# A gated cross-attention and feed-forward block: reordered row sums, split transposes of x, identities made by VectorE

## What was changed

The row sums of a turn's tile 0 come ahead of the low parts of o for groups 2 and 3. Tile 3 is not folded by GpSimd: VectorE sums its whole row, between x_low of block 2 and x_low of block 3. TensorE makes the first two of the sixteen products of the queries (six matmuls) ahead of the transposes of the last block of x. The identities and the band are made by VectorE from an index row, which goes to DRAM and comes back as a column. In the first chunk Wo's high and low parts come ahead of exp and maxima of tile 2, and several neighbours swap places.

```diff
@@ sync
             load_x(0)
+            sp.wait_ge(iota_made, 8)
+            sp.dma_start(iota_dram.rearrange("p o -> o p"), iota[0:1, :P]).then_inc(iota_out, 16)
             sp.dma_start(swk[:], by_block(wk)).then_inc(wk_in, 16)
+            sp.wait_ge(iota_out, 16)
+            sp.dma_start(part[:, 0:1], iota_dram).then_inc(part_in, 16)
             for b in range(B):
                 sp.dma_start(sctx[:, b, :], ctx[b]).then_inc(ctx_in, 16)
...
@@ gpsimd
-            nc.gpsimd.memset(ident[:], 0.0).then_inc(zero_made, 1)
-            nc.gpsimd.memset(identb[:], 0.0).then_inc(zero_made, 1)
-            pool.wait_ge(zero_made, 2)
-            for eye in (ident, identb):
-                nc.gpsimd.affine_select(out=eye[:], in_=eye[:], compare_op=ALU.not_equal, fill=1.0, base=0,
-                                        pattern=[[-1, P]], channel_multiplier=1).then_inc(const_made, 1)
...
                 for j in range(1, 4):
-                    fold(c, j)
+                    if j < 3:
+                        fold(c, j)
                     p_low(c, j - 1)
                     normalise(c, j)
@@ tensor, turn
                 project(c - 1, 3)
-                transpose_x(c + 1, 2, DB)
-                queries(c + 1)
+                transpose_x(c + 1, 2, 3)
+                queries(c + 1, 0, 2)
+                transpose_x(c + 1, 3, DB)
+                queries(c + 1, 2)
@@ tensor, first chunk
             scores(0, 6)
+            scores(0, 7)
             value_images(0)
-            scores(0, 7)
             queries(1)
@@ scalar, first chunk
-            exps(0, 2)
-            p_high(0, 1)
             for kb in range(DB):
                 act.wait_ge(set_mm, 22 + kb)
                 nc_a.activation(WoT_hi[:, kb, :], work[:, (1 + kb) % 4, :], ACT.Copy).then_inc(set_hi, 1)
+            exps(0, 2)
+            p_high(0, 1)
             x_high(1, 0, DB)
+            exps(0, 3)
+            value_images(0)
+            p_high(0, 2)
             for b in range(1, B):
                 value_high(b)
-            value_images(0)
-            p_high(0, 2)
-            exps(0, 3)
-            q_high(1, 0)
-            q_high(1, 1)
+            for m in range(DB):
+                q_high(1, m)
             p_high(0, 3)
-            q_high(1, 2)
-            q_high(1, 3)
@@ vector
+            v.memset(iota[:, 0:1], 0.0).then_inc(iota_made, 1)
+            for n in range(7):
+                dve.wait_ge(iota_made, n + 1)
+                v.tensor_scalar(iota[:, 2 ** n:2 ** (n + 1)], iota[:, :2 ** n], float(2 ** n), None,
+                                ALU.add).then_inc(iota_made, 1)
...
+            dve.wait_ge(part_in, 16)
+            v.tensor_scalar(ident[:], iota[:, :P], part[:, 0:1], None, ALU.is_equal).then_inc(const_made, 1)
+            v.tensor_scalar(identb[:], iota[:, :P], part[:, 0:1], None, ALU.is_equal).then_inc(const_made, 1)
...
@@ vector, turn
                 softmax(c, 2)
+                sums(c, 0)
                 o_low(c - 1, 2)
                 o_low(c - 1, 3)
-                sums(c, 0)
...
                 residual(c - 1, 3)
-                x_low(c + 1, 2, DB)
-                sums(c, 3)
+                x_low(c + 1, 2, 3)
+                whole_sums(c, 3)
+                x_low(c + 1, 3, DB)
@@ vector, first chunk
-            softmax(0, 4)
-            softmax(0, 5)
             for kb in range(DB):
                 dve.wait_ge(set_hi, 5 + kb)
                 v.tensor_tensor(WoT_lo[:, kb, :], work[:, (1 + kb) % 4, :], WoT_hi[:, kb, :].bitcast(f32),
                                 ALU.subtract).then_inc(set_ev, 1)
+            softmax(0, 4)
+            softmax(0, 5)
             x_low(1, 0, DB)
             sums(0, 2)
...
```

More of the change, by code:

```diff
@@ L108, in build @@
         (ident, identb, bq_sb, gates, wsc, sd, stat2, rstd2, gm, gmr, scl, hmax,
-         newt, ve2, wam, fixed, vm, ones77, bk_sb, small_end) = place(
+         newt, ve2, wam, fixed, vm, ones77, part, bk_sb, small_end) = place(
             base,
@@ L120, in build @@
             ("newt", [P, 2, CH * 4], f32), ("ve2", [P, CH * 4], f32),
-            ("wam", [P, 3, 2], f32), ("fixed", [P, 3, 4], f32), ("vm", [P, 8], f32), ("ones77", [KEYS, P], f32),
+            ("wam", [P, 3, 2], f32), ("fixed", [P, 3, 4], f32), ("vm", [P, 8], f32), ("ones77", [KEYS, P], f32), ("part", [P, 2], f32),
             ("bk_sb", [P, DB], f32))
@@ L168, in build @@
             ("bv_sb", [KEYS, D], f32), ("band", [KEYS, BANDW], fp16))
+        iota, _ = place(w_at, ("iota", [P, 2 * 2 * P], f32))
         assert set_end <= att_at + 4 * I + I
@@ L193, in build @@
         score = stack.enter_context(nc.psum_tensor("score", [P, 4, 512], f32))
+        iota_dram = nc.dram_tensor("iota_dram", [P, 1], f32, kind="Internal").ap()
         kc_dram = nc.dram_tensor("kc_dram", [P, 2, DB, B * KEYS], f32, kind="Internal").ap()
@@ L205, in build @@
         wk_in, wv_in, wq_in, wo_in, ctx_in = map(sem, ("wk_in", "wv_in", "wq_in", "wo_in", "ctx_in"))
-        small_in, mask_in, const_made, zero_made = map(sem, ("small_in", "mask_in", "const_made", "zero_made"))
+        small_in, mask_in, const_made, ones_made, iota_made, iota_out, part_in = map(
+            sem, ("small_in", "mask_in", "const_made", "ones_made", "iota_made", "iota_out", "part_in"))
         set_mm, set_hi, set_ev, gates_made = map(sem, ("set_mm", "set_hi", "set_ev", "gates_made"))
@@ L314, in _ @@
             load_x(0)
+            sp.wait_ge(iota_made, 8)
+            with nc.allow_non_contiguous_dma(reason="one index to a partition"):
+                sp.dma_start(iota_dram.rearrange("p o -> o p"), iota[0:1, :P]).then_inc(iota_out, 16)
             sp.dma_start(swk[:], by_block(wk)).then_inc(wk_in, 16)
+            sp.wait_ge(iota_out, 16)
+            with nc.allow_non_contiguous_dma(reason="one index to a partition"):
+                sp.dma_start(part[:, 0:1], iota_dram).then_inc(part_in, 16)
             for b in range(B):
@@ L320, in _ @@
                          mask.rearrange("a b (c p j) k -> p (a b c) (j k)", p=P, j=4)).then_inc(mask_in, 16)
+            sp.wait_ge(band_made, 1)
             sp.dma_start(swv[:], by_block(wv)).then_inc(wv_in, 16)
@@ L488, in _ @@
             scale1(0)
[L489 to L493, removed]
+            nc.gpsimd.memset(ones77[:], 1.0).then_inc(ones_made, 1)
             for padded in (Ph, Pl):
@@ L587, in transposed @@
                     last.then_inc(set_mm, 1)
-            pe.wait_ge(const_made, 2)
+            pe.wait_ge(const_made, 1)
             pe.wait_ge(wk_in, 16)
@@ L639, in value_bound @@
                 psum = take()[:, :B]
-                pe.wait_ge(const_made, 3)
+                pe.wait_ge(ones_made, 1)
                 pe.wait_ge(v_top, B)
@@ L659, in transpose_x, with queries @@
                     last.then_inc(xt_mm, 1)
-            def queries(c):
-                for m in range(DB):
-                    if c == 1:
+            def queries(c, first=0, last=DB * DB):
+                for n in range(first, last):
+                    m, kb = n // DB, n % DB
+                    if c == 1 and kb == 0:
                         pe.wait_ge(v_imaged, m + 1)
[L665 to L671, removed]
+                    if m == 0:
+                        pe.wait_ge(xt_lo, 4 * c + kb + 1)
+                    ms = slice(m * P, (m + 1) * P)
+                    made = three(work[:, m, :], WqT_hi[:, kb, ms], WqT_lo[:, kb, ms],
+                                 xnT_hi[:, kb, :], xnT_lo[:, kb, :], kb == 0, kb == DB - 1)
+                    if kb == DB - 1:
+                        made.then_inc(q_mm, 1)
             def scores(c, half):
                 j, hh = half // 2, half % 2
-                if half < 2:
-                    pe.wait_ge(q_lo, 4 * c + 2 * half + 2)
+                if half in (0, 1):
+                    pe.wait_ge(q_lo, DB * c + 2 * half + 2)
                 if half == 0:
@@ L701, in values @@
                         pe.wait_ge(pt_lo_in[n], 32 * c + 32)
-                pe.wait_ge(q_lo, 4 * c + 6 + 2 * half)
+                pe.wait_ge(q_lo, DB * (c + 1) + 2 * half + 2)
                 products((2 * half, 2 * half + 1), work, slice(0, TOK), slice(0, TOK))
@@ L853, in _ @@
             pe.wait_ge(b2_step, 5)
-            pe.wait_ge(const_made, 4)
+            pe.wait_ge(const_made, 3)
             pe.wait_ge(h_made, IB * CH)
@@ L1182, in plain @@
                 v.tensor_copy(out, psum).then_inc(set_ev, 1)
+            v.memset(iota[:, 0:1], 0.0).then_inc(iota_made, 1)
[3 more added lines that the diff above has]
+                                ALU.add).then_inc(iota_made, 1)
+            for n in range(7, 9):
+                dve.wait_ge(iota_made, n + 1)
+                v.tensor_scalar(iota[:, 2 ** n:2 ** (n + 1)], iota[:, :2 ** n], float(2 ** n), None,
+                                ALU.add).then_inc(iota_made, 1)
+            dve.wait_ge(part_in, 16)
```

(11 more changed lines are left out.)

## The program it belongs to

```
x   = x + tanh(g_xattn) * (softmax(LN(x) Wq' + bq) K' / sqrt(32), masked) V Wo' + bo)   # x: 4 x 2048 x 512
x   = x + tanh(g_ffn)   * down( silu(gate(q8(LN(x)))) * up(q8(LN(x))) )                # I = 1408
# K and V come from ctx (4 x 77 x 512), 16 heads of 32; softmax runs over 77 keys
# q8: values rounded to 8 bits with one scale for the whole tensor; weights with one scale a row
```

## Where the time went without the edit

| what | before |
| --- | --- |
| median of 3 runs | 1234.65 us (1232.94 to 1234.81) |
| profiled execution, its time | 1233.55 us |
| span of its profile | 1231.7 us |
| TensorE busy in the span | 1136.5 us (92%) |
| VectorE, ScalarE, GpSimd busy in the span | 901.6, 714.6, 560.7 us |
| one turn, values to values (397.6 to 439.0 us): TensorE, VectorE, ScalarE, GpSimd busy | 39.61, 31.03, 30.19, 32.13 us |
| start of three matmuls against Wq (423.98 us) to the start of the next three (424.67 us) | 0.69 us |
| GpSimd's fold of one tile; VectorE's sum of the folded tile; VectorE's sum of a whole tile (last turn) | 1.53; 0.80; 1.43 us |
| first work of GpSimd after its opening memsets (identity) | 12.91 us |
| landing of the 1 MB of Wk after its issue at 1.18 us | 9.2 us |

### Its profile

The page is one execution under the profiler, slowest core; times in us unless marked ns, Lnnn a source line. Parts: engine busy times, 40 slices in busy tenths (PEclk is TensorE's granted clock), DMA queues, the critical chain, the costliest instruction groups (busy, mean ns, idle before and its releaser), DMA issues. The chain is left out here.

```text
span 1231.7 us, 17514 instructions
## 1 busy us (share of the span) xinstructions
PE 1136.5 (92%) x6467; PEld 714.4 (58%) x6467; DVE 901.6 (73%) x1308; ACT 714.6 (58%) x1150; POOL 560.7 (46%) x433
## 2 busy tenths in 40 slices
PE   5968999999998999999999968999999999799997
PEld 4656777677766776776777643434444444344443
DVE  2665777777776777777767847989898998666663
ACT  4556777777777777777667343454433433555551
POOL 3246887788778877887788630000000000022222
PEclk9988999999999999999999988999999999899999
DMA  8024655665556556645553354878576521499997
GB/s 303 32 50 128 128 116 143 178 128 117 144 152 138 129 143 153 134 114 147 128 119 65 88 156 127 291 220 294 199 254 237 132 64 35 186 310 312 313 258 106
DMA packets 248669, 199.26 MB, mean 162 GB/s; under 512 B 225671, under 2 KB 226183, under 8 KB 237064
## 3 DMA queue, kind: packets, MB, share of 16 engines
q1 hardware_dynamic: 242344, 181.36, 51.5%
q0 software_dynamic: 4608, 16.78, 7.5%
q10 hardware_dynamic: 1632, 0.01, 0.1%
HBM read 79.10 MB, written 64.88 MB: 117 GB/s over the span
## 5 line engine op out<-in xcount | busy, mean ns | idle before, releaser
L831 PE MATMUL work<-xqT,W_T 128*128 128x512 bf16 x1024 | 234.8, 381 | 5.9 <-DVE hs L1488 5.1
L831 PEld LDWEIGHTS work<-xqT,W_T 128*128 128x128 bf16 x1024 | 97.0, 98 | 136.3 <-DVE hs L1488 14.3
L514 POOL TENSOR_TENSOR Pl<-Pr,Ph 128x1232 f16<-128x1232 f32 x64 | 156.8, 2450 | 20.1 <-ACT Ph L930 20.1
L1132 ACT ACTIVATE sil<-work,wsc 128x512 f32<-128x512 f32 x128 | 87.7, 686 | 123.4 <-PE work L831 122.1
L864 PE MATMUL work<-Wd_T,hq 128*128 128x512 bf16 x704 | 153.6, 382 | 3.9 <-DVE hq L1543 3.9
L552 POOL PARTITION_ALL_REDUCE gmr<-gm x1 | 0.4, 354 | 325.7 <-DVE gm L1521 325.7
L507 POOL TENSOR_TENSOR Pr<-Pr,r 128x1232 f32<-128x1232 f32 x64 | 144.1, 2252 | 5.0
L500 POOL TENSOR_TENSOR fd<-Pr 128x624 f32<-128x624 f32 x60 | 92.3, 1538 | 90.6 <-ACT Pr L922 90.6
L864 PEld LDWEIGHTS work<-Wd_T,hq 128*128 128x128 bf16 x704 | 69.0, 98 | 88.8 <-issue 6.8
L1488 DVE SCALAR_TENSOR_TENSOR hs<-work,wsc,sil 128x512 f32<-128x512 f32 x128 | 95.4, 747 | 32.4 <-ACT sil L1132 32.3
L930 ACT ACTIVATE Ph<-Pr 128x1232 f16<-128x1232 f32 x64 | 78.8, 1231 | 58.7 <-POOL Pr L507 57.4
(11 more groups left out here) (183 smaller groups left out, 2396.8 us busy)
## 6 DMA issues: line engine op xcount, KB each, us to landing
h_dram<-hs SPq DMA_DIRECT2D x20, 1408.0 KB, 8.4
hl<-h_dram SPq DMA_DIRECT2D x15, 1408.0 KB, 12.2
xs<-in_x SPq DMA_DIRECT2D x16, 1024.0 KB, 5.0
out_x<-xs SPq DMA_DIRECT2D x16, 1024.0 KB, 5.0
x<-out_x SPq DMA_DIRECT2D x16, 1024.0 KB, 10.8
out_x<-y POOLq DMA_DIRECT2D x16, 512.0 KB, 12.5
out_x<-y_more POOLq DMA_DIRECT2D x16, 512.0 KB, 12.2
hl_more<-h_dram SPq DMA_DIRECT2D x5, 1408.0 KB, 11.0
```

The lines of the kernel that those rows point to most:

```text
L514: nc.gpsimd.tensor_tensor(by_head(Pl[:, n, :H * KEYS], KEYS), by_head(Pr[:, j, :]), by_head(Ph[:, n, :H * KEYS], KEYS), ALU.subtract).then ...
L831: last = nc.tensor.matmul(psum, W_T[:, k, kb, it * P:(it + 1) * P], xqT[:, half, kb, :], start=(kb == 0), stop=(kb == DB - 1))
```

## On the chip

The kernel needs nearly the same time, 0.33% more.

The changed kernel takes 1237.97 us (median of 9 runs, 1234.88 to 1238.95), the kernel before 1233.81 us beside it (9 runs, 1231.46 to 1235.07). The ratio is 1.0033, with a 95% interval of 1.0021 to 1.0044: slower by about 4 us.

The account below looks back on a forecast made before the run. The prediction took the turns to be bound by a loop through x's transposes, x_high, p_high and GpSimd's p_low of tile 2, tile 3 and the DMA. +7 us in turns and -3.5 us in setup gave 1238 us, 8 in 10 between 1226 and 1246.

Parts of the forecast that it names:

- two terms that were too large: Whole kernel: about 7 us lost over 14 turns, and 3.5 us given back by the setup.
- GpSimd is freed, but its p_low of tile 2 cannot start before p_high: Turns: GpSimd drops a 1.53 us fold, but p_high, behind x_high of block 3, ends only 0.2 us before p_low starts.
- p_low of tile 2 comes about 0.6 us later: Turns: 1.4 us of matmuls replace a 0.59 us wait, delaying p_low about 0.6 us; a turn loses 0.3 to 0.7 us.
- forecast 0.8: Turns: x_high of block 3 and p_high of tile 2 come about 0.8 us later.
- the second slack: Turns: p_high of tile 2 ends only 0.2 us before GpSimd's p_low of tile 2 starts.
- The queries wait nearly a microsecond for x_low behind the whole sum: Turns: VectorE's whole sum, 1.43 us and the inverse, precedes x_low of block 3; queries wait nearly a microsecond.
- The setup gives 3.5 us back: Setup: an earlier identity and a shorter wait for Wo's low parts offset 3.5 us of the turns' loss.
- the 2 us that the identity was to give: Setup: the index column arrives behind Wk at about 10.4 us, so TensorE starts some 2 us earlier.
- 1 to 2 us were to stay won: Setup: of the 9.3 us wait for Wo's low parts; exp and images behind it are held in their turn.
- +7 - 3.5: Whole kernel: turns' loss of about 7 us less the setup's 3.5 us, giving about 1238 us.
- The way to the other side, at 1218 us: GpSimd's earlier sums reach the landing, 25.0 us of turn waits halve, setup keeps 4 us; chance of faster 0.30.

Follow-up runs that it names:

- the split alone: Kernel before, with TensorE's first six query matmuls put ahead of the transposes of x's block 3 in the turns: ratio 1.0017, 1235.94 us.

## Looking back

### Why the prediction was right: the loop through p_high, and two terms that were too large

The forecast was 1238 us, with 1226 to 1246 as the range; 1237.97 us came. The mechanism was right; that the sum fell so near is luck, since two of its terms were too large in opposite ways. The main cause is the one that it named. In a turn the values of a chunk wait for all of its probabilities, and these wait for a chain: x's last transposes, x_high of block 3, p_high of tile 2 behind it on ScalarE, GpSimd's p_low of tile 2, and tile 3 behind that. The change puts six query matmuls ahead of the last transposes and so moves the whole chain back: p_low of tile 2 starts about 0.25 us later after the start of the values, and the twelve turns whose last DMA is not late are 0.24 us longer in the mean. With the change as it was but p_high of tile 2 put ahead of x_high of block 3, the kernel took 1228.85 us, 0.44% less than before instead of 0.33% more, and the values' wait in the turns went from 11.3 us to 0.3 us (15.6 and 4.5 us in all, less 4.3 and 4.2 us in the last turn). With the split put back to the old order, and the rest of the change kept, it took 1229.6 us, a ratio of 0.9960. With the split alone added to the kernel before, the ratio was 1.0017 (1.0007 to 1.0027), a loss.

Point by point:

- **GpSimd is freed, but its p_low of tile 2 cannot start before p_high: right.** GpSimd ended tile 2's normalise 24.88 us after the values instead of 26.6 us and then stood idle 3.43 us. Its idle time ahead of all p_low went from 20.1 to 75.4 us.
- **p_low of tile 2 comes about 0.6 us later: the size was off.** It came about 0.25 us later (28.32 us after the values against 28.06). The chain from the transposes was moved by the expected kind of amount (x_high of block 3 by 0.62 us, forecast 0.8). But before the change GpSimd itself held p_high and p_low of tile 2, with its normalise of tile 2 and its fold of tile 3. The timeline of the kernel before (start us, duration us, engine, line, operands):

```profile
422.03 2.25 POOL L507 TENSOR_TENSOR Pr<-Pr,r 128x1232 f32<-128x1232 f32 x1
424.24 1.55 POOL L500 TENSOR_TENSOR fd<-Pr 128x624 f32<-128x624 f32 x1
425.73 2.45 POOL L514 TENSOR_TENSOR Pl<-Pr,Ph 128x1232 f16<-128x1232 f32 x1
```

The normalise ended at 424.28 us and p_high started at 424.31 us, 0.23 us after the end of x_high; p_low started as the fold ended, 0.19 us after the end of p_high. The forecast had counted the second slack and missed the first: it took p_high to wait for x_high alone. In the kernel after, p_high starts at the end of x_high and p_low 0.08 us after p_high. So the loop costs about 14 x 0.25 = 3.5 us and not 7 us. That is the term that was mis-sized.
- **The queries wait nearly a microsecond for x_low behind the whole sum: right, 1.06 us a turn, but it is not what makes the kernel slower.** VectorE's sum of tile 3's whole row now stands ahead of x_low of block 3. With that x_low put first the wait fell from 14.9 to 10.0 us in all, the values' wait grew from 15.6 to 18.4 us, and the time fell by no more than the noise (ratio 1.0022, 1.0009 to 1.0035, against 1.0033). And with p_high ahead the kernel was faster than before with all 14.9 us of that wait in place. TensorE waits there instead of waiting for the probabilities.
- **The setup gives 3.5 us back: too large.** The setup is the identities made by VectorE and the new order of the first chunk. Of the 2 us that the identity was to give, 0.6 us came: the column did arrive behind Wk, but Wk itself landed at 12.3 us instead of 10.4 us, since its issue now waited for the index row (4.50 us instead of 1.18 us). Over the eight profiles TensorE starts at 12.05 to 12.89 us with the setup and at 13.50 to 13.94 us without it. Of the 9.3 us at Wo's low parts, of which 1 to 2 us were to stay won, 6.1 went, but a new wait of 5.4 us for the images of V came in. ScalarE makes them behind exp of tile 3, as forecast; the timeline of the kernel after:

```profile
85.95 1.23 ACT L926 ACTIVATE Pr<-Pr 128x1232 f32<-128x1232 f32 x1 [5.18 <-DVE Pr L1259]
87.09 1.67 ACT L1043 ACTIVATE Vb<-work 128x448 f16<-128x448 f32 x4
```

From the start of the last product of ctx and Wk to the first values the five profiles with the setup take 82.6 to 83.9 us, and the three without it 82.6 to 83.2 us: the new order of the first chunk wins nothing that shows. The first values start 0.73 us earlier in the profile of the whole change. The setup by itself, with the old turns, measured a ratio of 1.0014 (0.9999 to 1.0029): no gain at the end.
- **The sum was right because its two terms were too large by 2 to 3 us each, in opposite ways.** +7 - 3.5 stood, in the profiled pair, for +4.95 us in the turns, -0.73 us ahead of them and +0.8 us behind. Some 3.5 us of the turns' loss are the loop; the rest, about 1.5 us, are for the most part two turns, the first and the eighth, whose last DMA lands 0.8 us later each. The forecast had no term for these.
- **The way to the other side, at 1218 us, did not come about,** since what GpSimd finished earlier never reached the landing. But it names what lay in the change: with the hold taken away in either manner, the whole sum and the earlier sums of tile 0 do carry through, and the kernel is faster than before by 0.40 to 0.44%.

What stays open is whether the setup costs something of its own. The interval of the setup by itself, 0.9999 to 1.0029, holds 1, and the new turns without it measured 1.0027 against 1.0033 with it. That the late DMA of the first and the eighth turn comes with the setup is seen in the profiles (next section but one), not explained.

### What to carry to other kernels

When an engine is relieved, look for what its next instruction waits for in the order of the other engines' programs: here GpSimd's gain of about 1.7 us a turn ended at a ScalarE instruction that stood behind a transpose of TensorE. Filling a short wait of the fullest engine (0.59 us here) with other work of the same engine delays whatever followed that wait, and a loop that runs through it grows, although the busiest engine shows no more idle time there. The longest new wait in a list need not be the cost: shorten it and see whether the time moves or only another wait grows. And a forecast that an instruction is held by one thing needs a look at what else it waits for: here p_high of tile 2 was held 0.23 us longer by GpSimd, which took up that much of a delay of 0.62 us.

### What was not expected of the hardware

GpSimd's first instruction that is no memset starts at 12.9 to 13.4 us in all eight profiles, whatever it is: the select of the identity at 12.91 us in the kernel before, after 11.84 us idle, and the first power of the norm at 13.08 us in the one after, after 10.06 us idle though its input was ready at about 11.95 us. Both are put down to "issue". The line of the kernel before:

```profile
12.91 0.28 POOL L461 TENSOR_SCALAR_AFFINE_SELECT ident<-ident 128x128 f32<-128x128 f32 x1 [11.84 <-issue]
```

Taking the identity off GpSimd thus moved that delay to the norm. The Trainium skill (GPSIMD Engine Reference, section 2.1, Instruction dispatch) states that the first call of a freshly loaded GpSimd kernel pays a load of its code of approximately 6 us that shows no instruction in the profile. The traces show such a stretch without an instruction, but a longer one, 11.84 us in the kernel before, where the profile shows nothing else that was waited for; that it is a load of code no run here shows.

The transposing DMA that ends a turn lands in 3.3 to 3.5 us in about half of the turns, and up to 1.1 us later in the others. Of the 120 such landings (15 in each of the eight profiles) 55 have no packet of instruction loading between issue and landing and take 3.3 to 3.5 us; the 65 with such a packet take 3.4 to 4.6 us, 3.8 us in the median, and all landings over 3.55 us are among them. Two windows of turn 8, of the kernel before and then of the one with the setup alone (queues with packets, MB and share; issues with count and us to landing):

```profile
q1 hardware_dynamic: 2311, 0.58, 82.8%
...
PT_lo<-Pl SPq DMA_TRANSPOSE x1, 3.5
```

```profile
q14 instruction: 1, 0.01, 0.4%
...
PT_lo<-Pl SPq DMA_TRANSPOSE x1, 4.4
```

No run set these packets apart, so this is a pairing and not a cause that was shown. In turns 1 and 8 the late landings went with the setup part. From the start of the last p_low of turns 1 and 8 to the values behind it, the four profiles with the setup part in which the values still wait for the landing show 7.02 to 7.37 us, and the three without it 6.22 to 6.51 us.

A turn can lose more than its late landing. In the kernel with the setup alone TensorE had waited 1.64 us when the values of turn 9 began, and its granted clock fell for about 3 us. Timeline, of the start of turn 8 and of turn 9, and then the stretches (us, busy time of each engine and count, granted clock, DMA share, GB/s):

```profile
396.84 0.62 PE L733 MATMUL work<-PT_hi,Vb 128*32 128x512 f16 x8 [1.69 <-DMA PT_lo<-Pl]
397.27 0.38 PE L733 MATMUL work<-PT_lo,Vb 128*32 128x512 f16 x1
...
438.44 0.93 PE L733 MATMUL work<-PT_hi,Vb 128*32 128x512 f16 x8 [1.64 <-DMA PT_lo<-Pl]
439.11 0.63 PE L733 MATMUL work<-PT_lo,Vb 128*32 128x512 f16 x1
```

```profile
437.00:440.00 3.00, 1.56 (x18) 0.78 (x22) 1.44 (x2) 0.00 (x0) 1.25 (x1) 0.77 1.20 277
440.00:443.00 3.00, 3.00 (x29) 1.48 (x22) 0.77 (x2) 1.40 (x4) 0.00 (x0) 0.66 1.07 333
443.00:446.00 3.00, 3.00 (x44) 1.44 (x42) 2.54 (x4) 2.31 (x4) 1.53 (x1) 1.00 0.78 293
```

The granted clock of 0.66 to 0.77 is a mean of stretches at the lower level, 1.2 GHz, and at the upper one; a matmul takes 0.63 us there and 0.38 us at full clock, and the turn took 42.32 us instead of 40.86 us before. With x_low of block 3 put first, the same turn began after the same wait of 1.64 us, the granted clock was 0.66 from 440 to 443 us, and the turn took 42.2 us. Between 116 and 680 us these two are the only falls of the granted clock in the eight profiles. At the start of turn 8, a wait of 1.69 us was followed by matmuls of 0.38 us, so such a wait does not always do it, and that it is the cause is not shown.
